# Four recurrences among the slots of the first sort, scatters in four lanes, and queries and keys in three rounded parts

## What was changed

Four recurrences instead of two follow the slots, each in four visits: one of its three projections after each of three slots, all through bank 5, and the turn after the fourth. VectorE rounds the rest of the weights right after the slots of the second sort are known. Each scatter waits for the one four before it. The sorted table comes back in three loads instead of two. The number that marks a token's row comes from GpSimd instead of VectorE. GpSimd no longer waits for the recurrences before it brings results home. The queries and keys of sequences 2 to 7 are formed in three rounded parts; ScalarE rounds xn1T before it copies it, VectorE forms its rest from PSUM in place of GpSimd, and there are three such buffers instead of two.

```diff
-LATE = 2
-TURN_AFTER = (2, 4)
+LATE = 4
+EARLY = SEQS - LATE
+VISITS = 4
+SOON = FULL + 3
+LANES = 4
-SPLIT_AT = 2
+SPLIT_AT = VISITS * LATE + 2
...
# SyncE: three loads of the sorted table
-            for h, n in enumerate((slice(0, FULL), slice(FULL, SORTED))):
-                sp.wait_ge(scattered[h], 16 * PT[h])
+            for h, n in enumerate((slice(0, FULL), slice(FULL, SOON), slice(SOON, SORTED))):
+                if h < PARTS:
+                    for i in range(LANES):
+                        sp.wait_ge(lanes[i], 16 * in_lane(i, P0[h] + PT[h]))
                 sp.dma_start(sorted_sb[:, n, :], rows_t[:, n, :]).then_inc(sorted_in[h], 16)
...
# GpSimd: scatters, and the way home
                 for t in range(P0[h], P0[h] + PT[h]):
+                    wait(pool, lanes[t % LANES], 16 * (t // LANES))
                     pool.indirect_dma_start(
                         sorted_rows, bass.IndirectOffsetOnAxis(ap=slot[:, t:t + 1], axis=0),
-                        rows[:, t, :], None).then_inc(scattered[h], 16)
+                        rows[:, t, :], None).then_inc(lanes[t % LANES], 16)
...
-            pool.wait_ge(s["rec_turned"], SEQS)
-            pool.wait_ge(s["rec_scan"], SEQS)
-            pool.wait_ge(s["experts1_in"], 16 * 3)
             for n in range(SORTED):
...
                 bring_home(n)
+                if n == SPLIT_AT:
+                    pool.wait_ge(s["rec_turned"], SEQS)
+                    pool.wait_ge(s["rec_scan"], SEQS)
+                    pool.wait_ge(s["experts1_in"], 16 * 3)
...
-                if j + 1 < SEQS:
-                    rest_of(j + 1)
+                if j == 0:
+                    rest_of(1)
...
# ScalarE: late recurrences, rounding before the copy
+            def late_tanh(q, i):
...
-            def round_of(k):
-                act.wait_ge(s["c_xT"], k + 1)
-                wait(act, "m_gu", SLOTS * (k - 1))
-                nc.scalar.copy(xc_round[k % 2][:, :], xn1T[:, :]).then_inc(s["c_round"], 1)
+            def round_of(k, bank):
+                act.wait_ge(s["c_turned" if bank else "c_xT"], k + 1)
+                wait(act, "m_gu", SLOTS * (k - 2))
+                if k == XCS - 1:
+                    act.wait_ge(y_home[1], 16 * (SORTED - Y_FIRST))
+                nc.scalar.copy(xc_round[k % XCS], ps[:, bank, :] if bank else xn1T[:, :]).then_inc(s["c_round"], 1)
...
                         if u == 14:
+                            round_of(k + 1, 6)
                             xn1T_out(k + 1, 6)
-                        if u == 16:
+                        if u == 17:
                             relu(k + 1, 0, 6)
-                        if u == 17:
-                            relu(k + 1, 1, 5)
+                    if u == 0 and 0 < j < SEQS - 1:
+                        relu(k, 1, 5)
...
# TensorE
+            def late_project(q, i):
+                if i == 0:
+                    pe.wait_ge(s["rec_act"], EARLY)
+                    pe.wait_ge(s["rec_out"], q)
+                if i == 1:
+                    pe.wait_ge(s["rec_keep"], 2 * q + 1)
+                if i == 2:
+                    pe.wait_ge(s["rec_gate"], q - EARLY + 1)
+                c = (2, 0, 1)[i]
+                pe.matmul(ps[:, 5, :], a0w[:, c * P:(c + 1) * P],
+                          xnT[:, q * SEQ:(q + 1) * SEQ], start=True, stop=True).then_inc(s["late_mm"], 1)
...
-            for q in range(3, SEQS - 1):
+            for q in range(3, EARLY):
                 rec_project(q)
                 rec_turn(q - 2)
...
+            def projected(k, i, bank):
+                w = slice(i * P, (i + 1) * P)
+                pe.wait_ge(s["c_rest"], k + 1)
+                pe.wait_ge(s["qk_split"], 1)
+                pe.matmul(ps[:, bank, :], qk_round[:, w], xc_round[k % XCS], start=True, stop=False)
+                pe.matmul(ps[:, bank, :], qk_round[:, w], xc_rest[k % XCS], start=False, stop=False)
+                pe.matmul(ps[:, bank, :], qk_rest[:, w], xc_round[k % XCS], start=False,
+                          stop=True).then_inc(s[("c_q", "c_k")[i]], 1)
...
                 late_slot(n)
-                for i in range(LATE):
-                    if n == TURN_AFTER[i]:
-                        rec_turn(SEQS - LATE + i)
+                if n < VISITS * LATE:
+                    q, i = EARLY + n // VISITS, n % VISITS
+                    if i < 3:
+                        late_project(q, i)
+                    else:
+                        rec_turn(q)
...
-                        if u == 15:
-                            query(k + 1, 6)
                         if u == 16:
-                            key(k + 1, 5)
+                            projected(k + 1, 0, 6)
+                        if u == 17:
+                            projected(k + 1, 1, 5)
...
# VectorE
-            groups_of_tiles(FULL, SORTED, steps[0:1, :], step_by[:, :])
-            for q in range(2, SEQS - LATE):
-                rec_value(q)
-                rec_scan(q)
-                if q - 2 < GROUPS:
-                    rest_of_w0(q - 2)
...
+            rest_of_w0(0)
+            rest_of_w0(1)
+            rec_value(2)
+            rec_scan(2)
+            rest_of_w0(2)
...
+            rest_of_w0(3)
+            for q in range(3, EARLY):
                 rec_value(q)
                 rec_scan(q)
...
+            groups_of_tiles(FULL, SORTED, steps[0:1, :], step_by[:, :])
...
+                if n < VISITS * LATE and n % VISITS == 2:
+                    rec_value(EARLY + n // VISITS)
+                    rec_scan(EARLY + n // VISITS)
...
+            def rest_of(k, bank):
+                dve.wait_ge(s["c_round"], k + 1)
+                nc.vector.tensor_tensor(xc_rest[k % XCS], ps[:, bank, :], xc_round[k % XCS].bitcast(F32),
+                                        ALU.subtract).then_inc(s["c_rest"], 1)
...
                         if u == 15:
+                            rest_of(k + 1, 6)
                             values_out(k + 1, 0, 4)
```

More of the change, by code:

```diff
@@ L51 @@
 ON_DVE = (1, 2)
-LATE = 2
-TURN_AFTER = (2, 4)
+LATE = 4
+EARLY = SEQS - LATE
+VISITS = 4
 WARM = 8
-REC_BANKS = (SEQS - LATE) * (6,) + LATE * (5,)
+REC_BANKS = EARLY * (6,) + LATE * (5,)
+SOON = FULL + 3
+LANES = 4
 BANKS = (0, 1, 7)
@@ L72 @@
 ATT_EPS = 1e-6
-MAGIC = float(1 << 23)
+MAGIC = float(3 << 22)
 C_ID, C_LOWER, C_CAUSAL, C_ONES = (i * P for i in range(4))
@@ L121, in gated_recurrent_moe_two_layers @@
         w2s = sb("w2s", [P, (E1 + 1) * P])
+        qk_round = sb("qk_round", [P, 2 * P], F32R)
+        qk_rest = sb("qk_rest", [P, 2 * P], F32R)
         vg_w = sb("vg_w", [P, P + E1])
@@ L131, in gated_recurrent_moe_two_layers @@
         xnT = sb("xnT", [P, SEQS * SEQ])
-        sorted_sb = sb("sorted_sb", [P, ROWS_AT + TILES, ROW])
-        rows = sorted_sb[:, ROWS_AT:ROWS_AT + TILES, :]
         slot = sb("slot", [P, TILES], U32)
@@ L138, in gated_recurrent_moe_two_layers @@
         home_f = sb("home_f", [P, SORTED])
+        token_no = sb("token_no", [P, SORTED])
         away = sb("away", [P, SORTED])
-        place_no = sb("place_no", [P, 1])
+        token_i = sb("token_i", [P, SORTED], I32)
         group = sb("group", [1, SORTED], I32)
@@ L173, in gated_recurrent_moe_two_layers @@
         group_f = sb("group_f", [1, SORTED])
-        past = sb("past", [P, SORTED, STEPS])
+        past = sb("past", [1, SORTED, STEPS])
         usum = sb("usum", [P, most, GROUPS])
@@ L230, in in_one_place @@
             return old + (new[:-1] if short > 0 else new)
+        HALF_E = E1 // 2 * SEQ
+        sorted_sb, spread0, xc2_round, xc2_rest = in_one_place(
+            [[("sorted_sb", [P, ROWS_AT + TILES, ROW], F32)]],
+            [("spread0", [P, HALF_E], F32), ("xc2_round", [P, SEQ], F32R), ("xc2_rest", [P, SEQ], F32R)])
+        rows = sorted_sb[:, ROWS_AT:ROWS_AT + TILES, :]
         w0_raw, w0_rest = in_one_place([[("w0_raw", [P, GROUPS * 2 * GU0], F32)]], [("w0_rest", [P, GROUPS * 2 * GU0], F32R)])
@@ L237, in gated_recurrent_moe_two_layers @@
             [[("sg0", [P, 2, 512], F32)]], [("xc1_round", [P, SEQ], F32R), ("xc1_rest", [P, SEQ], F32R)])
-        xc_round, xc_rest = (xc0_round, xc1_round), (xc0_rest, xc1_rest)
+        xc_round = (xc0_round[:, :], xc1_round[:, :], xc2_round[:, :])
+        xc_rest = (xc0_rest[:, :], xc1_rest[:, :], xc2_rest[:, :])
+        XCS = len(xc_round)
         td, scan, w13_round, of = in_one_place(
@@ L243, in gated_recurrent_moe_two_layers @@
             [[("h0", [P, 2, 512], F32), ("h0T", [P, 2, 512], F32)]], [("gu", [P, RING, 2, SEQ], F32)])
-        HALF_E = E1 // 2 * SEQ
-        spread = ((sorted_sb[:, 0:Y_FIRST, :].rearrange("p n c -> p (n c)")[:, 0:HALF_E], w0_raw[:, 0:HALF_E]),
+        spread = ((spread0[:, :], w0_raw[:, 0:HALF_E]),
                   (w0_raw[:, HALF_E:2 * HALF_E], w0d[:, 0:HALF_E]))
@@ L252, in gated_recurrent_moe_two_layers @@
             rec_mm rec_act rec_keep rec_x rec_scan rec_turned rec_out fused fused_out
```

(113 more changed lines are left out.)

## What the kernel has to compute

```python
# layer 0
xn = layernorm(x)
g = sigmoid(xn @ Wg.T + bg); v = tanh(xn @ Wv.T + bv); a = 0.001 + 0.998 * sigmoid(xn @ Wd.T + bd)
s = scan(h = a_t * h + (g * v)_t)                      # the recurrence, along the 512 tokens
# 4 groups of 2 experts; each token goes to its best group (macro), both experts of it weighted (micro)
y = sum_e w_e * (silu(xn @ gate_e) * (xn @ up_e)) @ down_e
x = x + s * silu(y)
# layer 1
xn = layernorm(x)
q, k = elu(xn @ Wq.T + bq) + 1, elu(xn @ Wk.T + bk) + 1;  v = xn @ Wv.T + bv
s = causal_linear_attention(q, k, v) @ Wo.T + bo
# 8 experts, the top 2 of each token weighted with their softmax scores, and one shared expert
y = sum_e score_e * (silu(xn @ w1_e) * (xn @ w3_e)) @ w2_e + shared(xn)
x = x + s * silu(y)
```

## Baseline

| what | us |
|---|---|
| median of 3 runs | 418.92 |
| lowest, highest | 404.73, 420.53 |
| profiled execution, its own time | 406.22 |
| span in the profile | 404.2 |
| TensorE (PE) busy | 380.6 |
| VectorE (DVE) busy | 269.8 |
| ScalarE (ACT) busy | 224.6 |
| GpSimd (POOL) busy | 219.2 |

### Profiler output for the unedited kernel

How to read it: one execution, slowest core, us unless ns; L and a number is a source line. 1 busy time by engine, 2 the same in 40 slices (tenths; PEclk the granted TensorE clock), 3 DMA queues, 4 the chain that set the end, 5 groups by cost and what they waited for, 6 DMA issues and landing times.

```text
span 404.2 us, 6279 instructions
## 1 busy us (share of the span) xinstructions
PE 380.6 (94%) x1853; PEld 280.6 (69%) x1853; DVE 269.8 (67%) x755; ACT 224.6 (56%) x447; POOL 219.2 (54%) x214
## 2 busy tenths in 40 slices
PE   7979898599999999899999999999999999999995
PEld 5665346488989888776667667677667676676772
DVE  5986994334434446529769679689599597676563
ACT  3484993345454575779573584574564654833221
POOL 4437677167633353336827827638539358268352
PEclk9677999699999999999999999999999999999999
DMA  8998311610003000051170230410600501404200
GB/s 234 236 295 329 101 47 49 169 51 27 20 28 101 26 24 19 19 198 65 76 240 0 96 143 0 165 71 1 238 0 11 225 1 29 208 0 144 95 26 27
DMA packets 26400, 38.70 MB, mean 96 GB/s; under 512 B 2640, under 2 KB 22608, under 8 KB 23936
## 3 DMA queue, kind: packets, MB, share of 16 engines
q1 hardware_dynamic: 24224, 33.87, 25.7%
q0 software_dynamic: 2144, 4.44, 3.3%
HBM read 29.22 MB, written 9.08 MB: 95 GB/s over the span
## 4 chain that ended last, share of the span: by engine, by line
PE 71%; DVE 14%; ACT 8%; issue 4%; another core or an unknown queue 2%; DMA 1%; POOL 1%; POOLq 0%; DVEq 0%; ACTq 0%
PE ps L967 10%; PE ps L858 7%; PE ps L958 7%; PE ps L956 6%; PE ps L957 6%; PE ps L838 4%; PE ps L840 4%; PE ps L868 4%; PE ps L839 4%; PE ps L779 3%; PE ps L942 3%; PE ps L895 2%; DVE score L1394 2%; PE ps L763 2%; DVE pr L1391 2%
## 5 line engine op out<-in xcount | busy, mean ns | idle before, releaser
L440 POOL TENSOR_TENSOR gu<-gu 128x512 f32<-128x512 f32 x64 | 84.2, 1321 | 86.4 <-DVE gu L1470 81.2
L956 PE MATMUL ps<-xc_round,w_round 128*128 128x512 f32 x144 | 82.8, 575 | 0.6 <-issue 0.5
L654 ACT ACTIVATE gu<-gu 128x512 f32<-128x512 f32 x64 | 40.3, 630 | 75.2 <-DVE gu L1470 75.1
L967 PE MATMUL ps<-gu,w2s 128*128 128x512 f32 x144 | 73.5, 593 | 0.5 <-POOL gu L440 0.5
L404 POOL DMA_INDIRECT home_y<-sorted_sb,home x35 | 34.1, 975 | 60.5 <-ACT sorted_sb L581 46.4
L958 PE MATMUL ps<-xc_round,w_rest 128*128 128x512 f32 x144 | 57.0, 396 | 0.0
L957 PE MATMUL ps<-xc_rest,w_round 128*128 128x512 f32 x144 | 56.4, 392 | 0.0
L1470 DVE TENSOR_TENSOR gu<-ps,w_raw 128x512 f32<-128x512 f32 x64 | 43.8, 687 | 19.0 <-PE ps L958 18.4
L1320 DVE TENSOR_TENSOR sx_rest<-ps,sx_round 128x128 fp32r<-128x128 f32 x35 | 10.2, 291 | 58.6 <-ACT sx_round L567 52.0
L576 ACT COPY h0T<-ps 128x512 f32<-128x512 f32 x35 | 20.6, 588 | 48.3 <-PE ps L868 40.7
L394 POOL DMA_INDIRECT sorted_rows<-sorted_sb,slot x32 | 33.8, 1055 | 17.8 <-issue 9.1
(11 more groups left out here) (202 smaller groups left out, 764.3 us busy)
## 6 DMA issues: line engine op xcount, KB each, us to landing
w_raw<-score_rows SPq DMA_DIRECT2D x8, 1024.0 KB, 6.5
sorted_sb<-score_rows SPq DMA_DIRECT2D x4, 1024.0 KB
w0d<-score_rows SPq DMA_DIRECT2D x4, 1024.0 KB, 7.0
sorted_rows<-zero_rows SPq DMA_DIRECT2D x1, 2358.0 KB, 17.7
xa<-in_x SPq DMA_DIRECT2D x8, 256.0 KB, 4.6
w_raw<-in_gate_up SPq DMA_DIRECT2D x1, 2048.0 KB, 15.3
xnT<-home_y SPq DMA_DIRECT2D x8, 256.0 KB, 6.9
out_x<-xa SPq DMA_DIRECT2D x7, 256.0 KB, 2.4
```

Source lines behind the costliest of these rows:

```text
L440: pool.tensor_tensor(gu[:, e % RING, 1, :], gu[:, e % RING, 0, :], gu[:, e % RING, 1, :], ALU.mult).then_inc(s["m_h"], 1)
L654: nc.scalar.activation(gu[:, e % RING, 0, :], gu[:, e % RING, 0, :], ACT.Silu).then_inc(s["m_sg"], 1)
L956: pe.matmul(bank, w13_round[:, c], xc_round[par][:, :], start=True, stop=False)
L967: pe.matmul(ps[:, 3, :], w2s[:, w * P:(w + 1) * P], gu[:, e % RING, 1, :], start=(e == 0), stop=(e == E1)).then_inc(s["m_y"], 1)
```

## On the chip

Change in run time: +4.8%.

| what | before | after |
|---|---|---|
| median, us | 417.38 (10 runs) | 423.02 (10 runs) |
| lowest, highest, us | 403.42, 420.53 | 421.15, 425.29 |
| profiled execution, its own time, us | 406.22 | 423.82 |
| span in the profile, us | 404.2 | 422.0 |
| PE, DVE, ACT, POOL busy, us | 380.6, 269.8, 224.6, 219.2 | 383.3, 269.7, 226.5, 215.4 |

The change made the kernel slower: all ten times after, 421.15 us and more, lie above all ten of before, the medians are 5.6 us apart, and the ratio is 1.0475, 95% interval 1.0424 to 1.0525. The two profiles differ by 17.8 us, while TensorE is busy only 2.7 us longer.

The account below looks back on a forecast made before the run. TensorE was taken as nearly full through the 35 slots and full through eight sequences; 8.7 - 3 - 7 - 1.9 + 3 came to about 0 against the shortest times (404.73, profiled 406.22), so 404 us, range 395 to 417.

Parts of the forecast that it names:

- a case that it gave a chance of 0.20: Whole kernel: slower by over 2%, chance 0.20; faster by over 2% had 0.42, within 2% 0.38.
- The work moved into the slots: In the 35 slots: three more projections at 2.59 us and two more turns at 0.44 us, +8.7 us.
- The earlier start: Ahead of the slots: with two recurrences taken out from before the weights' last rest, slots start earlier, 3 us gained.
- ScalarE's stand: Start of the slots: ScalarE's 6.19 us stand and the slow matmuls after it mostly gone, 7 us gained (counted 5 to 8).
- The clock: Start of the slots: if the stand stays and TensorE's clock is low there, slower, some 417 us; no chance of its own.
- The loop: Layer 1's loop: queries and keys in three rounded parts, 12 x 0.16 = -1.9 us; values behind the later xn1T copy, +3 us.
- The median: Whole kernel: the median 418.92 us reflects longer stands of the same kind, so the new median may lie near the short times.

## Looking back

### Why the prediction was wrong

The prediction was 404 us with a range of 395 to 417; the median was 423.02 us and the kernel slower, a case that it gave a chance of 0.20. The main cause of the slowdown is that work which TensorE used to do ahead of the slots, beside the scatters, was moved into slots that keep it full (slots 4 to 16 took 7.9 us longer), while the start that this made 5.7 us earlier was lost again to ScalarE, which stands until the scatters are out: slot 4 began 2.3 us later than before. The profiles, 17.8 us apart, put 11.8 us on the slots and their start, and 6.0 us on the loop of layer 1.

- **The work moved into the slots.** Forecast: three projections and two turns more, 8.7 us. With two late recurrences in place of four, the stretch from slot 4 to slot 16 took 6.4 us less, where six matmuls and two turns come to 6.0. From slot 4 to slot 16 the change added 7.9 us. This step held.
- **The earlier start.** Forecast: 3 us, because VectorE would be through with the weights' rest sooner. The first slot started 5.7 us earlier, at 53.55 instead of 59.25 us; before, it was VectorE that TensorE waited for there, so the reading was right and the size too small. But the start was not worth anything: slot 4 began at 80.52 us where it had begun at 78.26.
- **ScalarE's stand, the step that failed most.** The prediction saw ScalarE stand for 6.19 us until the last scatters had landed, and took this "as mostly gone, 7 us", because only four scatters would be under way and other instructions would be due at that moment. It had the end of the stand right and drew the wrong conclusion: what ends with the scatters does not move when ScalarE's program does. In the changed kernel these waits came to 10.1 us (in 1.1 of them the matmul that ScalarE waited for was still running) and ended at 74.2 us, since the last scatter still went out at 70.5 (before: at 72.0). With the scatters paused from 55 to 68 us, slot 4 started at 68.47 us, 12 us earlier, and a stand of 13.4 us came when they went on; with twenty scatters allowed under way instead of four, the stands stayed, at 8.2 and 2.9 us. Why ScalarE stands while GpSimd sends scatters isn't shown; the trace only calls the wait "remote".
- **The clock.** The prediction named the low clock among the strongest ways to the other side, at 417 us, and gave it no term of its own in the sum. With the projections gone, TensorE was busy 1.9 us of the five from 50 to 55 (before: 4.99), its clock fell to 0.50 of full speed, and the rounded matmuls of the first slots took 0.63 to 0.79 us instead of 0.39 to 0.50. A run that filled the gap with dummy matmuls held up the first slot by 12 us, so the clock's share is not told apart from the stands'. With two late recurrences TensorE's clock was 0.92 from 50 to 55 us, and slot 4 was no earlier for it. With the scatters paused it was 0.50 there, as in the changed kernel, and slot 4 started at 68.47 us all the same. So the low clock at the start of the slots is not what put slot 4 at 80.52.
- **The loop.** Forecast: -1.9 us for the three parts and +3 us for values that wait for the copy of xn1T behind the rounding, +1.1 in sum. The loop cost 6.1 us: with it put back alone, a sequence took 28.21 instead of 29.29 us. The wait of the values was right: 3.4 us in six waits, and 3.1 us came back when the copy of xn1T alone went first again. What the sum lacked is a wait of 4.6 us, six of 0.77, ahead of each sequence's first down product. The relus of the key had moved into the start of the next sequence. There they stand ahead of two table loads of 1.28 us each, and everything behind them on ScalarE, up to the silu that releases the down product, came later. The two waits, 8.0 us, less the 1.9 us gained, are the 6.1 us. That the longer wait comes from the relus is read from the trace; it wasn't tried alone.
- **The late slots.** 1.6 us that no term held. GpSimd's split of the second layer's weights went from slots 2 to 11 to slots 18 to 27, on top of the layer norm of the first sequence. The timeline of the changed kernel shows VectorE held beside GpSimd's operations:

```profile
149.91 1.42 DVE L1415 TENSOR_TENSOR gy<-gy,sT 128x512 f32<-128x512 f32 x1
...
154.48 1.98 DVE L1431 TENSOR_SCALAR var<-mv 128x4 f32<-128x4 f32 x1
...
155.14 1.28 POOL L436 TENSOR_TENSOR w_rest<-w_raw,w_round 128x512 fp32r<-128x512 f32 x1
```

The first took 0.68 us before the change and 1.42 here, beside a GpSimd operation from 149.48 to 150.78 us. The second takes 0.158 us in the median and 1.98 here, and ends at 156.46 us, with GpSimd's at 156.42. The slots that followed the two (26 and 27) started 3.93 and 3.35 us after the ones ahead of them, where it had been 3.19 and 2.86 us, so 1.2 of the 1.6 us lie there. The Trainium skill (SBUF — State Buffer, section "SBUF: two separate sides") says that VectorE and GpSimd share a pair of ports which one of them holds for a whole instruction, on VectorE's side for instructions in a 2-port mode or with two inputs in SBUF. For the first operation, with two such inputs, the trace agrees. For the second only the ends agree: VectorE had begun 0.66 us before GpSimd. The same section says that ScalarE never waits on anyone at these ports. By that rule its stands beside the scatters have another cause; no run here shows which. With two late recurrences the split falls on slots 10 to 19, and slots 16 to 34 take 56.5 us as before.
- **The median.** Forecast: that the longer times of before, such as the median of 418.92 us, were longer stands of the same kind, which the change would end. No time of the changed kernel lies below 421.15 us. Whether the longer times of before come from such stands wasn't tried.

### What to carry to other kernels

Work that a full engine did while it waited for something else is free there, and costs its whole length once it is moved into a stretch that keeps the engine full; before moving it, find the event that the next stage really starts on, here the end of the scatters, and ask whether it moves too. A wait that ends with another engine's work, as ScalarE's did here, stays with that work, whatever instructions stand there. In a loop where the engine has no slack, each change of order on a helper engine has to be followed to every product that waits for that engine, not only to the next one.

### What the runs showed of the hardware

- While GpSimd sent indirect scatters one every 1.26 us, ScalarE stood for up to 13.4 us though what it waited for had long been done, and recovered 2 to 4 us after the last one sent with nothing behind it; with home scatters going on behind, 7.7 us after the last of the first kind. Scatters 2.8 us or more apart, one per slot, brought no such stands. ScalarE also worked at full pace through the first twenty or so scatters, where it was busy 4.5 of 5 us, while in the run with the pause the first stand came with the fifth scatter behind it; what sets the onset stays open.
- A change of ScalarE's tables took 1.28 us in the trace, and the next activation began 0.02 us behind it.
- Three rounded parts of 0.23 us each cost TensorE 0.70 us for a 128x512 product, against 0.86 us in one float32 piece: the gain is a fifth, and the two added waits on other engines, 8.0 us against 1.9 us gained, were four times as much.
